# Last stage of an attention and expert kernel: TensorE sums x1 and both expert contributions in PSUM, in place of GpSimd and VectorE

### What is the reference?

```python
x = layernorm(x + attention(x))           # x1, then normalised: this is "x1" below
x = layernorm(x + experts(x))             # eps 1e-5, no scale or shift
# experts: softmax router over E=8, the best K=2 per token, weights renormalised;
# out[t] = sum over both of w[t,e] * (silu(x W1[e]) * (x W3[e])) @ W2[e]
# 16 x 256 = 4096 tokens of D = 128, all float32
```

### What does the change do?

In the last stage TensorE gets one PSUM bank for each of the 8 blocks. It first multiplies the identity with x1 for all 8 blocks, and then, block by block as the loads land, with the two contributions, accumulating in the same bank. VectorE takes the statistics from PSUM, and ScalarE reads PSUM when it writes the output. GpSimd's and VectorE's additions are gone.

```diff
-            f_made, f_x, f_bn, f_join = sem("f_made"), sem("f_x"), sem("f_bn"), sem("f_join")
+            f_x, f_bn, f_join = sem("f_x"), sem("f_bn"), sem("f_join")
+            total = [c6.enter_context(nc.psum_tensor(f"total{n}", [P, TB * D], F32)) for n in range(NBLK)]
...
-            @block.gpsimd
-            def _(pool):
+            @block.tensor
+            def _(pe):
                 for n in range(NBLK):
-                    pool.wait_ge(f_load[n], 16 * TOPK)
-                    nc.gpsimd.tensor_tensor(made[:, 0, of_block(n), :], made[:, 0, of_block(n), :],
-                                            made[:, 1, of_block(n), :], ALU.add).then_inc(f_made, 1)
+                    nc.tensor.matmul(total[n][:], ident[:], y_sb[:, of_block(n), LOG:WIDE], start=True, stop=False)
+                for n in range(NBLK):
+                    pe.wait_ge(f_load[n], 16 * TOPK)
+                    for k in range(TOPK):
+                        mm = nc.tensor.matmul(total[n][:], ident[:], made[:, k, of_block(n), :].rearrange("p n d -> p (n d)"),
+                                              start=False, stop=k == TOPK - 1)
+                    mm.then_inc(f_x, 1)
...
-                        nc.scalar.activation(fo[:, n % 4, t, :], made[:, 0, i, :], ACT.Identity,
+                        nc.scalar.activation(fo[:, n % 4, t, :], total[n][:, t * D:(t + 1) * D], ACT.Identity,
                                              scale=frs[:, i:i + 1], bias=fshift[:, i:i + 1]).then_inc(f_fo, 1)
...
-                    dve.wait_ge(f_made, n + 1)
-                    nc.vector.tensor_tensor(made[:, 0, blk, :], made[:, 0, blk, :], y_sb[:, blk, LOG:WIDE],
-                                            ALU.add).then_inc(f_x, 1)
                     dve.wait_ge(f_x, n + 1)
-                    for t in range(n * TB, (n + 1) * TB):
-                        nc.vector.bn_stats(fst[:, t, :], made[:, 0, t, :]).then_inc(f_bn, 1)
+                    for t in range(TB):
+                        nc.vector.bn_stats(fst[:, n * TB + t, :], total[n][:, t * D:(t + 1) * D]).then_inc(f_bn, 1)
```

### What does the profiler show before the change?

The page is one execution under the profiler, slowest core; times in us unless marked ns, Lnnn a source line. Parts: engine busy times, 40 slices in busy tenths (PEclk is TensorE's granted clock), DMA queues, the critical chain, the costliest instruction groups (busy, mean ns, idle before and its releaser), DMA issues. The chain is left out here.

```text
span 626.1 us, 12072 instructions
## 1 busy us (share of the span) xinstructions
PE 485.1 (77%) x3962; PEld 429.6 (69%) x3963; DVE 371.4 (59%) x910; ACT 245.5 (39%) x550; POOL 240.9 (38%) x272
## 2 busy tenths in 40 slices
PE   1668999999999999999830007999999999999000
PEld 0558778778777778787620007999999999998000
DVE  6554677778777877778463003565555555555095
ACT  3453555565555655565100003333333333332037
POOL 5527970005006800581068710433344333443160
PEclk9977999999999999999875557999999999999655
DMA  8902650000001100010013108878888888782273
GB/s 290 339 1 106 234 200 1 1 3 1 1 2 40 32 1 2 32 40 2 2 52 90 54 24 303 263 267 282 279 265 262 270 281 274 261 261 94 62 231 117
DMA packets 49764, 83.28 MB, mean 133 GB/s; under 512 B 5392, under 2 KB 34576, under 8 KB 44592
## 3 DMA queue, kind: packets, MB, share of 16 engines
q1 hardware_dynamic: 43152, 69.99, 33.8%
q0 software_dynamic: 4656, 9.75, 4.4%
q10 hardware_dynamic: 1904, 2.89, 1.3%
HBM read 61.29 MB, written 21.31 MB: 132 GB/s over the span
## 5 line engine op out<-in xcount | busy, mean ns | idle before, releaser
L1540 POOL DMA_INDIRECT made_rows<-yt,to_i x80 | 76.7, 958 | 142.7 <-DVE yt L1514 130.5
L426 POOL DMA_INDIRECT expert_rows<-y_sb,slot_i x64 | 68.4, 1069 | 126.6 <-DVE slot_i L344 107.5
L1496 DVE TENSOR_TENSOR hT<-pU,sg 128x512 f32<-128x512 f32 x80 | 55.3, 691 | 73.9 <-PE pU L1416 73.0
L1466 ACT ACTIVATE sg<-pG 128x512 f32<-128x512 f32 x80 | 47.8, 598 | 120.2 <-PE pG L1416 90.8
L1433 PE MATMUL pD<-w_sb,hT 128*128 x640 | 78.1, 275 | 0.9 <-DVE hT L1496 0.9
L1433 PEld LDWEIGHTS pD<-w_sb,hT 128*128 128x128 f32 x640 | 74.6, 192 | 1.1 <-issue 1.1
L1031 DVE TENSOR_TENSOR am<-pAT,causal 128x768 f32<-128x768 f32 x64 | 60.7, 949 | 20.2 <-PE pAT L614 20.2
L634 PE MATMUL pO<-am,vs 128*64 128x256 f32 (+1 forms) x512 | 55.7, 339 | 2.4 <-DVE am L1031 2.4
L1407 PE MATMUL pX<-ident,xt 128*128 128x128 f32 x80 | 15.8, 280 | 44.9 <-DMA xt<-expert_rows 44.9
L1414 PE MATMUL pG<-x_hi,wt 128*128 128x256 f32 x160 | 49.1, 307 | 0.0
L613 PE MATMUL pAT<-qd,kd 64*128 64x256 f32 x256 | 45.6, 430 | 2.8 <-DVE am L1031 1.7
(11 more groups left out here) (231 smaller groups left out, 1258.7 us busy)
## 6 DMA issues: line engine op xcount, KB each, us to landing
wt<-expert_parts SPq DMA_DIRECT2D x40, 1024.0 KB
xt<-expert_rows SPq DMA_DIRECT2D x40, 133.0 KB, 2.3
expert_parts<-high SPq DMA_DIRECT2D x16, 256.0 KB, 2.6
expert_parts<-w_lo SPq DMA_DIRECT2D x16, 256.0 KB, 2.4
made<-made_rows SPq DMA_DIRECT2D x16, 256.0 KB, 4.4
x_sb<-in_L_attn_x SPq DMA_DIRECT2D x4, 512.0 KB, 8.9
w_lo<-in_L_ffn_W ACTq DMA_DIRECT2D x1, 2048.0 KB, 14.5
w_lo<-in_L_ffn_W SPq DMA_DIRECT2D x1, 2048.0 KB, 11.1
```

What stands on the lines that cost most here:

```text
L426: nc.gpsimd.indirect_dma_start(out=rows_d[:, :], out_offset=bass.IndirectOffsetOnAxis(ap=slot_i[:, k, t:t + 1], axis=0), in_=y_sb[:, t, LO ...
L1466: nc.scalar.activation(sg[:, a], pG[a][:], ACT.Silu).then_inc(t_silu, 1)
L1496: nc.vector.tensor_tensor(hT[:, r % 2, 2 * a:2 * a + 2, :], pU[a][:], sg[:, a], ALU.mult).then_inc(t_hid, 1)
L1540: nc.gpsimd.indirect_dma_start(out=made_d[:, :], out_offset=bass.IndirectOffsetOnAxis(ap=to_i[:, r, n:n + 1], axis=0), in_=yt[:, r, n, :], ...
```

### How long did it take before?

| | |
|---|---|
| time, median of 3 runs (lowest to highest) | 627.12 us (625.13 to 629.38) |
| time of the profiled execution | 627.94 us |
| its span | 626.1 us |
| granted TensorE clock over the span | 0.897 of full speed |
| last stage: first load issued | 590.43 us |
| block 0: GpSimd's addition starts | 594.16 us |
| GpSimd's last addition starts | 606.2 us |
| VectorE's last statistics start | 618.7 us |
| last output of ScalarE starts | 622.9 us |

### What was predicted before the run?

ScalarE was to become the bound: first output at about 601.5 us, seven blocks of 2.07 us, a last of 1.63 us and a 2.7 us store end at 620.3 us. Predicted: 621.5 us, 8 times in 10 between 618 and 625.5.

### Did it help?

Faster: a run takes 0.55% less time than it did.

The kernel with the change takes 624.25 us (median of 6 runs, 622.05 to 626.58) against 629.1 us for the kernel before, run beside it (625.13 to 629.9). The ratio is estimated at 0.9945, with a 95% interval of 0.9918 to 0.9971: 0.55% faster, about 3.5 us (1.8 to 5.2 us by the interval). The two medians alone lie 4.85 us apart. The profiled execution took 624.18 us, with a span of 622.1 us.

A forecast was written before the change was run, and what follows sets the result against it.

The forecast's parts named there:

- The price of a product: Last stage, TensorE: a matmul of 512 columns was to take 0.49 us at full clock and 0.98 us at half clock.
- x1's products stand in front of the first output: Last stage's start: eight products of x1 from about 590.6 us to near 597, block 0's contributions near 598, first output 601.5.
- the clock would be half for some 5 us: TensorE after its long idle: clock near half, 0.54, over 5 us, so five of x1's products at half clock, three at full.
- GpSimd's disturbance of VectorE: Last stage: VectorE's small operations take about 1.2 us while GpSimd adds; five such stretches, some 5 us, should go.
- ScalarE would become the bound: Last stage after the change: ScalarE can't go below 2.07 us a block and sets the pace; VectorE needs about 1.7 us.
- The side sum for a low clock: Last stage with TensorE's clock low throughout: a gain of about 4 us less time instead of 5.8 us.
- the main sum: Last stage with five x1 products at half clock and three at full: span 620.3 against 626.1 us, 5.8 us less.
- The way to the other side: Float32 512-column matmul costs over four of 128, clock stays half: TensorE at 3 us a block, about 632 us; slower 0.06.

### Why was the prediction right in direction and too high in gain?

The change made the kernel 0.55% faster, 3.45 us in the last stage (35.67 to 32.22 us from the issue of its first load to the end of the span). The forecast was 5.8 us off the span in its sum, and 5.6 us in the stated time (621.5 against 627.12 us). Within 1% was held to be the likeliest, and so it came out. The main cause of the outcome is this: the outputs behind the first are quicker by 5.93 us (22.38 to 16.45 us from the start of ScalarE's first output to the end), and TensorE takes 2.48 us of it (the first output starts 15.77 us after the first load's issue, 13.29 us before). That is because a float32 product of 512 columns takes TensorE 0.86 us, and 1.71 us in the first 6 us, at half clock. Of the 5.93 us, 2.21 us come from GpSimd's absence and 3.72 us from the pace of a block, which falls from 2.39 us on VectorE to 1.81 us on ScalarE. A kernel in which TensorE sums only the two contributions and VectorE still adds x1 shows this: it takes 20.17 us behind the first output.

- **The price of a product was the step that failed.** The forecast said that sixteen matmuls of 128 columns took 1.95 us at full clock, 0.12 us each, so that one of 512 columns would take 0.49 us, and 0.98 us at half clock. The row counts records, and a float32 product leaves two; the loops of the program issue 8 products of that kind for each tile of the expert stage. So the row says 0.24 us for 128 columns, and measured are 0.86 and 1.71 us for 512. The products of x1 and block 0's pair were to be done 7.6 us after the first load's issue, and were done 11.86 us after it; the first output was forecast at 11.1 us and came at 15.77 us. The other 0.4 us lie in the statistics of two blocks and ScalarE's Ln and Exp, 3.9 us where 3.5 us were forecast.
- **That x1's products stand in front of the first output was right.** With them left out the stage took 29.37 us in place of 32.22 us. With 22 products of no use ahead of the stage, which keep the clock at 2.4 GHz, it took 29.28 us. So either one gives back about 2.9 us. The two do not add up as they stand: without x1's products TensorE waits for the first loads (4.3 us) and then starts at half clock.
- **That the clock would be half for some 5 us was nearly right.** The clock rose 6 us after TensorE resumed work. The low clock cost 2.94 us, as the kernel with the 22 extra products shows.
- **GpSimd's disturbance of VectorE was right.** With GpSimd's addition taken out of the old kernel, and nothing else, the stage took 29.88 us in place of 35.67 us: 1.3 us for the addition itself ahead of the first block, the rest disturbance, 4.5 us, where some 5 us were forecast. The five stretched operations took 5.1 us more than they take alone, so the forecast had their size; 0.68 us of it is not gained, since VectorE then waits for block 1's loads. No small VectorE operation took over 0.3 us any more.
- **That ScalarE would become the bound was right, its pace was mis-sized.** Forecast were 2.07 us a block, the old distance less the idle time. Measured were 1.81 us. An output from PSUM took 453 ns against 478 ns from SBUF, and when ScalarE needn't wait for VectorE its next Ln starts before the last output has ended (607.02 against 607.14 us). From the first output to the end it took 16.45 us, where 18.8 us were forecast. That this error went against the first one was luck: 4.7 us too early at the first output, 2.35 us too slow behind it, so that 2.35 us are left between the 29.87 us forecast and the 32.22 us measured for the stage.
- **The side sum for a low clock** gave about 4 us of gain with the clock at half throughout. By the forecast's own prices ten products then take 9.8 us, 2.4 us more than in the main sum, and the gain is 3.4 us.
- **The way to the other side** was that 512 columns cost more than four products of 128 and that the clock stays at half, 3 us a block. The price was high against the 0.49 us of the sum, but 0.86 us is not more than four times 0.24 us. The clock rose before the first contribution was summed. TensorE became the pace only when x1's products were put between the blocks: 2.58 us a block, a stage of 35.38 us, and a whole time not told from before (ratio 1.0018, 0.9994 to 1.0042).

A part of ScalarE's 2.35 us could be read before the change. The forecast counted seven distances of 2.07 us and a last block of 1.63 us, but the last two blocks have no Ln and Exp between them, as ScalarE's last row before shows:

```profile
620.23 3.17 ACT L1603 ACTIVATE fo<-made,fshift,frs 128x128 f32<-128x128 f32 x8
```

That is 3.17 us for two blocks, where the forecast had 3.70 us.

What stays open: whether a cheaper form of the products would take the rest. The expert stage has products of another type, fp32r, of 256 columns, which follow each other 0.12 us apart at full clock where a float32 one of 256 columns took 0.44 us. The sum in that form wasn't run, neither for its time nor for its accuracy.

### What carries over to other kernels?

Count the issues in the program before dividing a profile row by its count: a float32 product leaves two records here, and its price is 0.86 us for 512 columns at full clock. Work moved to TensorE after a long idle (11.9 us here) started at half clock and stood in front of everything behind it, so ask first when the first result leaves the engine, and only then what pace it holds. Taking work off GpSimd can be worth more than its own operations on the way to the first result: 1.3 us of addition ahead of the first block came with 4.5 us of blocked VectorE time.

### What did the runs show of the hardware?

- A float32 product of 512 columns against a 128x128 identity: 1.71 us at 1.2 GHz, 0.86 us at 2.4 GHz, two records each. Of 256 columns: 9.66 us for 22, 0.44 us each, at 2.4 GHz.
- The clock stayed up through a pause: after 9.66 us of products that ended at 585.7 us, TensorE was idle for 2.4 us and still ran at 2.4 GHz when it resumed. After 11.9 us without work it resumed at 1.2 GHz.
- Small VectorE operations on 128x4 elements, 0.15 to 0.17 us alone, took 1.1 to 1.26 us when GpSimd had just begun an addition of 128x512 elements, and ended within 0.03 us of it. An addition of GpSimd that began 0.01 us after one of VectorE took 1.81 us in place of 1.26 us.
- Statistics of 128x128 elements took 284 ns from PSUM and 281 ns from SBUF on VectorE, and the ScalarE output 453 ns from PSUM and 478 ns from SBUF.
